# Group-norm statistics from one product per pair of images, aggregated on VectorE

**Profiler page.** How to read it: one execution, slowest core, us unless ns; L and a number is a source line. 1 busy time by engine, 2 the same in 40 slices (tenths; PEclk the granted TensorE clock), 3 DMA queues, 4 the chain that set the end, 5 groups by cost and what they waited for, 6 DMA issues and landing times.

```text
span 108.6 us, 2853 instructions
## 1 busy us (share of the span) xinstructions
PE 100.9 (93%) x1008; PEld 87.7 (81%) x1008; DVE 70.3 (65%) x282; ACT 63.6 (59%) x186; POOL 55.2 (51%) x107
## 2 busy tenths in 40 slices
PE   5799999999999999999889799998899999999990
PEld 4488898988898799988669598875899999999670
DVE  1117687786877787773534879797576956665761
ACT  5036985928643776646426595867566557667520
POOL 1108500000888598885004264669998997753300
PEclk9999999999999999999999999999999999999999
DMA  2898800000000000000000000000000010011122
GB/s 73 245 348 227 329 12 6 0 3 0 3 0 6 0 0 0 6 0 0 0 6 0 0 12 0 0 0 6 0 0 0 0 48 31 26 48 51 48 68 77
DMA packets 3182, 4.57 MB, mean 42 GB/s; under 512 B 480, under 2 KB 2400, under 8 KB 3168
## 3 DMA queue, kind: packets, MB, share of 16 engines
q1 hardware_dynamic: 2160, 2.61, 7.3%
q10 hardware_dynamic: 1008, 1.78, 5.0%
HBM read 3.34 MB, written 1.05 MB: 40 GB/s over the span
## 4 chain that ended last, share of the span: by engine, by line
PE 77%; DVE 5%; POOL 4%; ACT 4%; DMA 3%; issue 3%; POOLq 1%; SPq 0%; DVEq 0%
PE banks L732 10%; PE banks L634 8%; PE banks L726 8%; PE banks L706 7%; PE banks L673 6%; PE banks L663 5%; PE banks L829 4%; PE banks L690 4%; PE banks L847 4%; DMA xt_in<-in_x_t 3%; PE banks L792 3%; PE banks L646 3%; PE banks L616 3%; PE banks L872 2%; PE banks L808 2%
## 5 line engine op out<-in xcount | busy, mean ns | idle before, releaser
L533 POOL TENSOR_SCALAR hidden<-first,ident_columns 64x260 f32<-64x260 f32 x16 | 19.7, 1230 | 18.6 <-DVE first L1241 17.7
L982 ACT ACTIVATE probs<-negated,lowest 128x256 f32<-128x256 f32 x48 | 23.9, 499 | 6.9 <-DVE negated L1139 6.8
L481 POOL TENSOR_TENSOR probs<-probs,inverse 128x256 f32<-128x256 f32 x30 | 17.9, 614 | 16.0 <-DVE inverse L1153 15.6
L990 ACT ACTIVATE probs_t<-banks 128x512 f32<-128x512 f32 x22 | 13.1, 595 | 9.9 <-PE banks L706 9.8
L732 PE MATMUL banks<-probs_t,v 128*128 128x256 f32 x56 | 15.2, 395 | 0.0
L1153 DVE RECIPROCAL inverse<-total 128x1 f32<-128x1 f32 x48 | 7.6, 160 | 10.3 <-ACT probs L982 9.8
L706 PE MATMUL banks<-ident_columns,probs 128*128 128x128 f32 x88 | 13.3, 273 | 0.0
L1139 DVE TENSOR_SCALAR_CACHE_REDUCE negated<-banks 128x256 f32<-128x256 f32 x32 | 12.1, 416 | 0.6 <-issue 0.2
L706 PEld LDWEIGHTS banks<-ident_columns,probs 128*128 128x128 f32 x88 | 10.5, 141 | 0.8 <-POOL probs L481 0.2
L732 PEld LDWEIGHTS banks<-probs_t,v 128*128 128x128 f32 x56 | 9.8, 190 | 1.2 <-issue 0.2
L1145 DVE TENSOR_SCALAR_CACHE_REDUCE negated<-banks,v 128x256 f32<-128x256 f32 x16 | 7.1, 482 | 4.7 <-PE banks L673 4.6
(11 more groups left out here) (122 smaller groups left out, 208.6 us busy)
## 6 DMA issues: line engine op xcount, KB each, us to landing
out<-stream SPq DMA_DIRECT2D x7, 128.0 KB, 2.0
rows<-in_x_rows ACTq DMA_DIRECT2D x1, 768.0 KB, 6.2
xt_in<-in_x_t SPq DMA_DIRECT2D x1, 512.0 KB, 5.3
constants<-in_constants SPq DMA_DIRECT2D x1, 450.0 KB, 5.6
layer<-in_layer ACTq DMA_DIRECT2D x1, 256.5 KB, 3.6
xt_in<-in_x_t SPq DMA_DIRECT2D x2, 128.0 KB, 3.6
xt_in<-in_x_t SPq DMA_DIRECT2D x1, 256.0 KB, 4.4
rows<-in_x_rows ACTq DMA_DIRECT2D x1, 256.0 KB, 4.7
```

Of the source, the lines that this page charges most:

```text
L481: pool.tensor_tensor(probs[:, half(job), tile, :], probs[:, half(job), tile, :], inverse[:, at, tile:tile + 1].to_broadcast([TILE, TOKENS] ...
L533: pool.tensor_scalar(halves(hidden[HC:C, half(job), side]), strided(first[own, half(job)], SUMS, -SUMS, SUMS), column["b1n"][own], 0.0, AL ...
L982: nc.scalar.activation(probs[:, half(job), tile, :], negated[:, half(job), tile, :], ACT.Exp, bias=lowest[:, half(job), tile:tile + 1], sc ...
L990: nc.scalar.activation(flat(probs_t[:, half(job)]), probs_t_bank, ACT.Copy).then_inc(probs_t_ready, 1)
```

**Starting point.**

| what | value |
|---|---|
| time, median of 3 runs (lowest to highest) | 110.05 us (109.73 to 113.64) |
| profiled execution: time, span | 110.37 us, 108.6 us |
| granted TensorE clock | 1.000 |
| busy: PE, PE weight load | 93%, 81% |
| busy: VectorE, ScalarE, GpSimd | 65%, 59%, 51% |
| chain that ended last: PE, VectorE, GpSimd, ScalarE | 77%, 5%, 4%, 4% |

**Reference program.**

```python
def _L3_conv_ref(inputs, gn_gamma, gn_beta, wq, bq, wk, bk, wv, bv, wo, bo):
    GROUPS, EPS = 32, 1e-06
    B, H, W, C = inputs.shape
    xg = inputs.reshape(B, H, W, GROUPS, C // GROUPS)
    mean = jnp.mean(xg, axis=(1, 2, 4), keepdims=True)
    var = jnp.var(xg, axis=(1, 2, 4), keepdims=True)
    xg = (xg - mean) * jax.lax.rsqrt(var + EPS)
    x = xg.reshape(B, H, W, C) * gn_gamma + gn_beta
    ...  # q, k, v; softmax(q k^T / sqrt(C)) v, wo, + inputs
```

**Modification.** A single product per pair takes the place of the two. VectorE multiplies the pair's statistics (2 images x even and odd tokens x 3 values) by a one-hot table of a channel's place in its group, which gives 48 columns per channel with zeros outside its own place; a product with a block matrix of ones then puts the triples of all 4 members of the group on each of the members' partitions, and VectorE's `bn_aggr` combines 8 triples per image to mean and variance, from PSUM. GpSimd's spreads (five instructions per pair), the variance product and its bank are gone. Scale and shift are still made in slots 23, 25, 27 and 29.

```diff
-    half_average = np.kron(np.eye(GROUPS), np.full((size, size), 0.5 / size))
+    group_ones = np.kron(np.eye(GROUPS), np.ones((size, size)))
+    places = np.tile(np.eye(size), (GROUPS, 1))
...
-        ident_columns = sb("ident_columns", [C, C + len(COLUMNS)])
+        ident_columns = sb("ident_columns", [C, C + len(COLUMNS) + MEMBERS])
...
+        placed = sb("placed", [C, BATCH // PAIR, PAIR * 2, MEMBERS, 3])
+        group = sb("group", [C, BATCH, 2])
...
-        def mean_bank(pair):
-            return banks[:, 3 if pair < 2 else 6, 0:PAIR]
-
-        def variance_bank(pair):
-            return banks[:, 2 if pair == 0 else 7, 0:PAIR]
+        def group_bank(pair):
+            return banks[:, 3 if pair < 2 else 6, 0:PAIR * 2 * MEMBERS * 3]
...
-            def channel_spreads(pair):
-
-                this = slice(pair * PAIR, (pair + 1) * PAIR)
-                steps = pair * 4
-                pool.wait_ge(group_mean_ready, pair + 1)
-                pool.tensor_tensor(
-                    deviation[:, this], stats[:, this, :, 1],
...
-                pool.tensor_tensor(spread[:, this], spreads[:, this, 0], spreads[:, this, 1],
-                                   ALU.add).then_inc(spread_ready, 1)
...
                 if job.image == 0:
-                    pe.wait_ge(group_var_ready, 1)
                     pe.wait_ge(weights_ready[NORMED], 1)
...
-            def group_means(pair):
-                pe.wait_ge(mean_sum_ready, pair + 1)
+            def share_stats(pair):
+
+                pe.wait_ge(placed_ready, pair + 1)
 
                 if pair < 2:
                     pe.wait_ge(v_ready, (BATCH + BATCH - PAIR) + pair * PAIR)
                 elif pair > 2:
-                    pe.wait_ge(group_mean_ready, pair)
-                nc.tensor.matmul(mean_bank(pair), views["half_average"],
-                                 mean_sum[:, pair * PAIR:(pair + 1) * PAIR],
-                                 start=True, stop=True).then_inc(group_mean_psum, 1)
-
-            def group_variances(pair):
-                pe.wait_ge(spread_ready, pair + 1)
-                if pair == 0:
-                    pe.wait_ge(u_ready, 2 * BATCH)
-                else:
-                    pe.wait_ge(negated_ready, 2 * BATCH * TILES)
-                    pe.wait_ge(group_var_ready, pair)
-                nc.tensor.matmul(variance_bank(pair), views["half_average"],
-                                 spread[:, pair * PAIR:(pair + 1) * PAIR],
-                                 start=True, stop=True).then_inc(variance_psum, 1)
+                    pe.wait_ge(group_ready, pair)
+                nc.tensor.matmul(group_bank(pair), views["group_ones"],
+                                 placed[:, pair].rearrange("p c m s -> p (c m s)"),
+                                 start=True, stop=True).then_inc(group_psum, 1)
...
-                mean_pair, variance_pair = (completed_pair(job_at(now, k)) for k in (5, 6))
+                shared_pair = completed_pair(job_at(now, 5))
...
-            def sum_means(pair):
+            def place_stats(pair):
+                dve.wait_ge(stats_ready, (pair + 1) * PAIR)
+                shape = [C, PAIR * 2, MEMBERS, 3]
+                own = stats[:, pair * PAIR:(pair + 1) * PAIR].rearrange("p i e s -> p (i e) s")
+                nc.vector.tensor_tensor(placed[:, pair], own.unsqueeze(2).to_broadcast(shape),
+                                        places.unsqueeze(1).unsqueeze(3).to_broadcast(shape),
+                                        ALU.mult).then_inc(placed_ready, 1)
+
+            def group_stats(pair):
+
+                dve.wait_ge(group_psum, pair + 1)
+                per_image = 2 * MEMBERS * 3
+                for k in range(PAIR):
+                    found = nc.vector.bn_aggr(
+                        group[:, pair * PAIR + k],
+                        group_bank(pair)[:, k * per_image:(k + 1) * per_image])
+                found.then_inc(group_ready, 1)
+                dve.wait_ge(group_ready, pair + 1)
                 this = slice(pair * PAIR, (pair + 1) * PAIR)
...
+                nc.vector.tensor_scalar(group_var[:, this], group[:, this, 1], EPS, None,
                                         ALU.add).then_inc(group_var_ready, 1)
...
-                if moved_pair is not None:
-                    move_means(moved_pair)
-                if shifted_pair is not None:
-                    shifted_variance(shifted_pair)
+                if shared_pair is not None:
+                    group_stats(shared_pair)
```

More of the change, by code:

```diff
@@ L18 @@
 GROUPS = 32
+MEMBERS = C // GROUPS
 SHRINK = 0.01
@@ L79, in shape_constants @@
     mask = np.kron(np.eye(BLOCKS), np.ones((BS, BS)))
-    size = C // GROUPS
-    half_average = np.kron(np.eye(GROUPS), np.full((size, size), 0.5 / size))
+    size = MEMBERS
+    group_ones = np.kron(np.eye(GROUPS), np.ones((size, size)))
+    places = np.tile(np.eye(size), (GROUPS, 1))
     return {
         "ident": eye, "cas": cas(np.outer(c, c), C), "forward": np.hstack(forward),
-        "backward": np.hstack(backward), "mask": mask, "half_average": half_average,
+        "backward": np.hstack(backward), "mask": mask, "group_ones": group_ones,
+        "places": places,
     }
-CONSTANTS = ["cas", "forward", "backward", "mask", "half_average"]
+CONSTANTS = ["cas", "forward", "backward", "mask", "group_ones"]
 CONSTANT_WIDTHS = [C, FREQ, TILES * TILE, C, C]
@@ L193, in sem @@
             return ctx.enter_context(nc.semaphore(name))
-        ident_columns = sb("ident_columns", [C, C + len(COLUMNS)])
+        ident_columns = sb("ident_columns", [C, C + len(COLUMNS) + MEMBERS])
         ident = ident_columns[:, 0:C]
         column = {n: ident_columns[:, C + k:C + k + 1] for k, n in enumerate(COLUMNS)}
+        places = ident_columns[:, C + len(COLUMNS):C + len(COLUMNS) + MEMBERS]
         constants = sb("constants", [C, sum(CONSTANT_WIDTHS)])
@@ L378, in build @@
         back_psum, turned_ready = sem("back_psum"), sem("turned_ready")
[L380 to L383, removed]
+        stats_ready, placed_ready = sem("stats_ready"), sem("placed_ready")
+        group_psum, group_ready = sem("group_psum"), sem("group_ready")
+        group_var_ready = sem("group_var_ready")
         scale_steps, normed_ready = sem("scale_steps"), sem("normed_ready")
@@ L517, in norm_scales @@
                 pool.wait_ge(scale_steps, steps + 2)
-                pool.tensor_tensor(gn_product[:, this], gn_scale[:, this], group_mean[:, this],
+                pool.tensor_tensor(gn_product[:, this], gn_scale[:, this], group[:, this, 0],
                                    ALU.mult).then_inc(scale_steps, 1)
@@ L550, in slot @@
                 scale_pair = completed_pair(job_at(now, 6))
-                spread_pair = completed_pair(job_at(now, 5))
                 if ahead is not None and ahead.layer == NORMED:
                     normalize(ahead)
-                if spread_pair is not None:
-                    channel_spreads(spread_pair)
                 if scale_pair is not None:
@@ L641, in project_v @@
                 if job.image == 0:
-                    pe.wait_ge(group_mean_ready, 2)
+                    pe.wait_ge(group_ready, 2)
                     pe.wait_ge(weights_ready[NORMED], 5)
@@ L658, in values_of_pair @@
                 if job == Job(NORMED - 1, BATCH - PAIR):
-                    pe.wait_ge(group_mean_ready, 1)
+                    pe.wait_ge(group_ready, 1)
                 for i in range(PAIR):
@@ L749, in transpose_next_to_last @@
                 pe.wait_ge(turned_ready, BATCH)
-                pe.wait_ge(group_var_ready, BATCH // PAIR)
+                pe.wait_ge(group_ready, BATCH // PAIR)
                 pe.wait_ge(scaled_ready, (nth(job) - BATCH) * TILES)
@@ L914, in slot @@
                     values_of_pair(back1)
[L915 to L918, removed]
+                if shared_pair is not None:
+                    share_stats(shared_pair)
                 if now in PREPARED:
@@ L1205, in channel_stats @@
                                    stream[:, i, :]).then_inc(stats_ready, 1)
-            def sum_means(pair):
-                this = slice(pair * PAIR, (pair + 1) * PAIR)
[L1209 to L1221, removed]
+            def place_stats(pair):
[14 more added lines that the diff above has]
+                dve.wait_ge(group_ready, pair + 1)
+                this = slice(pair * PAIR, (pair + 1) * PAIR)
+                nc.vector.tensor_scalar(group_var[:, this], group[:, this, 1], EPS, None,
                                         ALU.add).then_inc(group_var_ready, 1)
@@ L1265, in slot @@
                 this, back1, back2, back3 = (job_at(now, k) for k in range(4))
-                moved_pair, shifted_pair = (completed_pair(job_at(now, k)) for k in (5, 6))
+                shared_pair = completed_pair(job_at(now, 5))
                 weighed, mixed = by_age(now, 2, 1), by_age(now, 4, 3)
@@ L1295, in slot @@
                 if completed_pair(mixed) is not None:
```

(5 more changed lines are left out.)

**After the run.** The kernel now needs 1.1% less time.

The changed kernel takes 108.63 us (median), the kernel before 110.25 us on the same occasions; the ratio is 0.989 with a 95% interval of 0.987 to 0.991. The profiled execution has a span of 107.2 us against 108.6 us. The forecast was 108.5 us. The ratio compares the faster executions of both kernels, while the medians also hold slower ones (up to 113.64 us), so the gain is 1.2 us by the ratio (1.0 to 1.4) rather than the 1.6 us between the medians.

A forecast was written before the change was run, and what follows sets the result against it. TensorE was taken to bound the kernel without a gap from 76.3 to 98.5 us, waiting on group statistics before; 1.09 + 0.3 + 0.24 - 0.1 = about 1.5 us gave 108.5 us, 8 times in 10 between 107.8 and 109.6.

The forecast's parts named there:

- The freed wait: Slot 25, TensorE's queue: without the variance product the mix starts at 75.55 instead of 76.64 us, freeing 1.09 us.
- What was waited for: Layer 2 to 3 handover: TensorE's queue reaches the variance product before its GpSimd input exists; it runs only at 76.29 us.
- The earlier copy: Copy of the transposed probabilities, started at 74.95 us: moves up an estimated 0.3 us as GpSimd's queue empties earlier.
- The two later products: Later TensorE-bound stretch: two variance products of 0.12 us each leave it, saving 0.24 us.
- The product that stays: TensorE's remaining statistics product, 48 columns instead of 2: expected to stay near 0.12 us.
- VectorE's added work: Aggregations and addition, 0.3 to 0.4 us more per pair, mostly inside VectorE's waits in layer 3; 0.1 us taken off.
- The way to the other side: Slots 22 to 24: VectorE as true gate delays residual and energies beyond the freed wait, 110.6 us; no separate chance given.
- handover: Passage from layer 2 to layer 3, slots 22 to 29, where 0.1 us was taken off for VectorE's added work.

**Why the prediction was right, and where it was not.**

**The outcome and its main cause.** The kernel went from 110.25 to 108.63 us, ratio 0.989 (0.987 to 0.991). The cause is that TensorE's in-order queue no longer holds a small product with a late wait ahead of ready work. In the kernel before, the variance product of the second pair of images stood in slot 25 of the pipeline ahead of a mix (TensorE's product of the transposed probabilities with the values). The mix's operands were there at 75.55 us, and it started at 76.5 to 76.6 us. With the product gone it starts 0.99 us earlier. Two runs show it from both sides. In the kernel before with the variance products of slots 25, 27 and 29 merely moved behind the mixes, the mix of slot 25 started 0.94 us earlier (ratio 0.994, 0.991 to 0.997). In the changed kernel with three unused second products put back in the old places, behind the old wait for VectorE, nothing of the gain was left (ratio to the kernel before 1.0005, 0.998 to 1.003).

**The freed wait, forecast 1.09 us.** The forecast took the mix to start as soon as its transposed probabilities are copied. Right in kind, near in size: 0.99 us of start, less 0.16 us because the mix takes 1.13 us with nothing in front of it and took 0.97 behind the product.

**What was waited for, forecast as GpSimd's spreads.** Wrong as the cause of the wait, though the sum survived, since the change removes the product with all its waits. The product also had to wait for VectorE's last softmax negation of layer 2, which frees its PSUM bank, and that came last: at 76.19 us, the spread at 76.05. With GpSimd's five instructions cut to one, the product did not move (12.21 us from layer 2's first statistics in both kernels; ratio 1.002, 0.998 to 1.006). Only with another bank besides did it come early, and the mix 0.81 us sooner (ratio 0.994, 0.990 to 0.997). The hint was in the trace of the kernel before: the spread named as releaser had ended 0.21 us before the product's weight load, the negation 0.07 us before. The chain showed the same as 0.23 us of unexplained "issue".

**The earlier copy, forecast 0.3 us.** This is the step that failed in the sum: with GpSimd relieved of the spreads, ScalarE's copy of the transposed probabilities was to start 0.3 us earlier. It didn't: the copy starts at 74.94 us, 74.95 before. GpSimd's queue did empty earlier, as forecast (the power that makes 1/sqrt(variance) started at 70.32 instead of 71.74), but so its two products that scale the probabilities, 73.24 to 74.42 before, now run from 71.82 to 73.00, over VectorE's placing of slot 24, the multiplication of the statistics by the one-hot table. That placing reads two operands from SBUF and took 0.52 us, ending 0.06 us after the GpSimd product; TensorE's product waited for it until 73.12, where its predecessor had begun at 72.98. With the placing reading one operand (its zeros left out) it took 0.20 us each time and the mix of slot 25 came 0.30 us earlier than in the changed kernel; with GpSimd's dropped work put back into the changed kernel, the placing started ahead of the GpSimd products, took 0.21 us, and the mix came 0.30 us earlier too. In both traces the 0.30 us is still there at the last u product. So dropping GpSimd's work was worth nothing here by itself, and by its timing it cost 0.3 us in the traces; the times of these two runs (ratios 0.987 and 0.989 to the kernel before, intervals 1.6 and 1.1 us wide) are too spread to confirm it. The Trainium skill, SBUF — State Buffer, section "Who interferes with whom", says that a VectorE instruction with two SBUF inputs contends with a GpSimd instruction that reads SBUF, and that the later one blocks until the other is done; the traces agree: 0.52 us where the placing started second, ending 0.06 us after the GpSimd product, and 0.21 us where it started first; slot 26 shows the other side, where the placing took 0.21 us and the pair of GpSimd products 1.24 us instead of 1.18.

**The two later products, forecast 0.24 us.** Mis-sized: dropping the variance products of slots 27 and 29 gave 0.46 us. The chain gave each product 0.12 us, but the mix behind it also took 0.97 us where it takes 0.86 alone, so each product cost 0.23 us. The product that stays, forecast near 0.12 us with 48 columns, takes 0.15 us, and the mix behind it 0.93 instead of 0.97.

**VectorE's added work, forecast to cost 0.1 us.** The aggregations take 0.38 us per pair and the addition 0.17, against 0.31 us for the copy and addition that they replace. In slots 22, 24, 26 and 28 they fell into waits that were there: nothing in the chain after 66 us is an aggregation. The only cost above 0.05 us was the placing's, told above. The way to the other side, VectorE as the true gate for 110.6 us (a time given without a sum), had assumed aggregations of 0.3 us each and a placing of 0.5 us. Two aggregations together took 0.38 us; the placing did take 0.44 to 0.52 us, three times of four, but only slot 24's was felt.

**The sum.** Forecast 1.5 us from 1.09 + 0.3 + 0.24 - 0.1; measured 0.99 - 0.16 + 0.46 = 1.29 us in the trace, and 1.0 to 1.4 us by the ratio. The missing 0.3 us and a wait 0.26 us smaller are partly made good by later products 0.22 us larger and a handover that took nothing beyond the placing. That the forecast 108.5 us lies 0.1 us from the median is in part luck: of its four terms only the first was near in size, and its cause of the wait was wrong.

**What to carry to other kernels.**

In an in-order queue the price of a small instruction is the wait that it brings to the ready work behind it, here 0.99 us for a product that takes 0.12 us where nothing is waited for. Ask first whether it can stand behind that work: the move alone gave 0.67 us of the 1.28. When one instruction waits for several things, compare the end of each with the start of the waiter, and don't trust the named releaser: a buffer that must come free is as good a candidate as the data. And when an engine is relieved, look at what its later work now runs beside: an operation with two SBUF operands on VectorE that starts while a GpSimd product runs took back 0.3 us here.

**What the runs showed of the hardware.**

- A VectorE `tensor_tensor` of 128x48 with both operands in SBUF takes 0.21 us when it starts ahead of a GpSimd product of 128x256 or between two, and 0.44 to 0.52 us when it starts 0.15 us or more inside one; it then ends some 0.06 us after that product. Started between the two products of a GpSimd pair it lengthened the pair from 1.18 to 1.24 us. The one-operand form of the same size took 203 to 204 ns four times of four, with an accumulator read of 83 ns behind it.
- Widening a float32 product from 2 to 48 columns took it from 0.12 to 0.15 us in a filled TensorE queue, and the mix behind it shrank from 0.97 to 0.93 us: together nothing. The presence of the 2-column product costs 0.23 us, of which 0.11 is the longer stretch of the mix behind it.
- `bn_aggr` from PSUM over 24 elements took 232 ns on average, two of them back to back 0.38 us.
